# Attention probabilities transposed in quarters of 32 rows, value products in four parts of 32 queries

## The chip, the cores and the metric

The kernel runs on 1 core of one Trainium2 chip. The metric is the device time of one execution in microseconds (us). Each kernel is run several times; the median counts. A profiled execution is one further run, recorded by the hardware profiler. Engines are named as in the profile: PE is TensorE's matmul, PEld its weight load, DVE is VectorE, ACT ScalarE, POOL GpSimd, SP SyncE.

## The reference

64 items of 128 rows and 384 columns pass through two layers of a graph convolution, then through one transformer block. The change lies in that block's attention, which works on each item alone:

```python
# b = 64 items, n = 128 rows, d = 384, h = 8 heads, dh = 48; all float32
q, k, v = split_heads(x @ wq + bq), split_heads(x @ wk + bk), split_heads(x @ wv + bv)
scores = einsum('bhqd,bhkd->bhqk', q, k) * dh ** -0.5 + attn_bias[:, None]
attn = softmax(scores, axis=-1)
ctx = einsum('bhij,bhjd->bhid', attn, v)
attn_out = ctx.transpose(0, 2, 1, 3).reshape(b, n, d) @ wo + bo
x = rmsnorm(x + attn_out); x = rmsnorm(x + silu(x @ w1 + b1) @ w2 + b2)
```

## The kernel before

Three phases follow each other: the graph convolution, the attention (`phase_attention`) and the feed-forward. Products of wide matrices are done in three passes of a shorter float32 form (`three_passes`, high and low parts); the score and value products and all transposes work on float32 itself. In the trace a float32 product is two pairs of a weight load and a matmul, a transpose is one pair.

The attention is a hand-written software pipeline. Every engine runs its own list of steps, `step(n)` for n from 0 to 67, and the engines meet by semaphores. In step n PE does, in this order:

1. `scores(n)`: for both halves w of the heads (W = 2) and four heads t (T = 4) the products of queries and keys, 32 rows deep, on four row tiles of the array (L1415, L1418). The output `p_sp[:, t, 0, w, :]` lies in bank t.
2. the value products of item n-2 (L1463): for each head two products of 64 queries, on two column tiles, from `pT_sb` (transposed probabilities, the weights) and `v_sb` (the moving operand, 49 columns: 48 values and a column of ones that gives the softmax's sum), into `p_c`.
3. three input transposes of item n+8 (L1435) and three context transposes of item n-3 (L1475).
4. the probability transposes of item n-1 (L1486), 8 of 128x128, one a head, into `p_sp[:, t, 1, w, :]`. They wait for the logits of item n (L1482) and the exponentials of item n-1 (L1483), since `p_sp`'s four banks are shared with the scores.
5. a projection of queries or keys for the next group of four items (L1152 to L1154), the values of item n+4, the output product of item n-3 (waits for `cT_lo`), and in every other step a second projection.

DVE turns the scores into logits (L1319), with the bias added, and takes the row maxima; ACT computes the exponentials (L1251) into `prob` and copies the transposed probabilities of all four banks to `pT_sb` in one instruction of 128x1024 (L1298). DVE divides `p_c` by its sums (L1356, L1358) into `context`. Steps 1 to 64 transpose probabilities, steps 2 to 65 multiply values, and the projections for a next group exist up to step 59.

Of the kernel before, what the change touches and what calls it, by code (L numbers as in the profile page):

```python
# [1007 lines left out]
def phase_attention(nc, ident, exponent, x_ring, x2_out, s_x1_in, x1_stores, s_x2_in, s_store, x1, adj, w_split,  # L1008
# [9 lines left out]
    T = 4  # L1018
    W = H // T
    VC = DH + 1  # L1020
# [4 lines left out]
    with ExitStack() as ctx:  # L1025
        def sb(name, shape, dt=F32):
            return ctx.enter_context(nc.sbuf_tensor(name, shape, dt))
# [17 lines left out]
        v_sb = [sb(f"b_v{s}", [128, H, VC]) for s in range(PERIOD)]  # L1045
        prob = [sb(f"b_prob{p}", [128, W, T, S]) for p in range(2)]
        neg_max = [sb(f"b_neg_max{p}", [128, W * T]) for p in range(2)]
        r_sum = sb("b_r_sum", [128, H])
        pT_sb = sb("b_pT_sb", [128, T, W, S])
# [10 lines left out]
        p_sp = ctx.enter_context(nc.psum_tensor("b_p_sp", [128, T, 2, W, S], F32))  # L1060
        p_qk = ctx.enter_context(nc.psum_tensor("b_p_qk", [128, NT], F32))
        p_c = ctx.enter_context(nc.psum_tensor("b_p_c", [128, 512], F32))
# [49 lines left out]
        def wait(eng, s, value):  # L1112
            if not isinstance(value, int) or value > 0:
                eng.wait_ge(s, value)
# [4 lines left out]
        def t_bank(j):  # L1119
            if j.static and j.no < PERIOD:  # L1120
                return (p_o, p_c, score_bank(0), score_bank(1))[j.no - GB][:, 0:D]
            return p_x[:, 0:D]

        def v_bank(j):
            if j.static and 0 < j.no < GB:
                return (p_qk, score_bank(2), score_bank(3))[j.no - 1][:, 0:D]
            return p_x[:, 0:D]
# [4 lines left out]
        def lead_items():  # L1132
            return [Item(0, b) for b in range(GB)]
# [5 lines left out]
        def next_group(n):  # L1139

            return n.over(GB) + 1

        def group_exists(n):
            return not n.static or 0 <= next_group(n) < n_batch // GB

        def prods_before(n, p):
            return next_group(n) * N_PROD + p

        def three_passes(eng, out, a, b, start, stop):
            a_hi, a_lo = a  # L1150
            b_hi, b_lo = b
            eng.matmul(out, a_hi, b_hi, start=start, stop=False)  # L1152
            eng.matmul(out, a_hi, b_lo, start=False, stop=False)
            return eng.matmul(out, a_lo, b_hi, start=False, stop=stop)  # L1154
# [14 lines left out]
        with nc.Block() as block:  # L1169
# [233 lines left out]
            @block.tensor  # L1403
            def _(pe):
                def scores(n):
                    pe.wait_ge(s_qk_sb, (n.over(GB) + 1) * N_PROD)

                    wait(pe, s_pT_sb, n.no - 1)
                    wait(pe, s_logit, n.no * W)
                    c = slice(n.sub * S, (n.sub + 1) * S)  # L1410
                    q, k = q_sb[n.par], k_sb[n.par]
                    for w in range(W):
                        for t in range(T):
                            r = slice(32 * t, 32 * t + 32)
                            pe.matmul(p_sp[:, t, 0, w, :], q[r, w, c], k[r, w, c], start=True, stop=False)  # L1415
                        for t in range(T):
                            r = slice(32 * t, 32 * t + 32)
                            mm = pe.matmul(p_sp[:, t, 0, w, :], q[r, W, c], k[r, W + w, c], start=False, stop=True)  # L1418
                    mm.then_inc(s_sc, 1)

                def product(n, p):
                    wait(pe, s_qk_sb, prods_before(n, p))
                    to = (n.over(GB) + 1) if n.static else n.off // GB + 1
                    a, c = divmod(p, KC)
                    hi, lo = ((wq_hi, wq_lo), (wk_hi, wk_lo))[a]
                    c = slice(c * 128, (c + 1) * 128)
                    for k in range(KC):
                        mm = three_passes(pe, p_qk[:, :], (hi[:, k, c], lo[:, k, c]),
                                          (xT_hi[to % 2][:, k, :], xT_lo[to % 2][:, k, :]), k == 0, k == KC - 1)
                    mm.then_inc(s_qk, 1)  # L1430

                def input_transposes(j):
                    pe.wait_ge(s_x[j.off % XR], j.over(XR) * 16)
                    for k in range(KC):
                        mm = pe.transpose(t_bank(j)[:, k * 128:(k + 1) * 128], x_in[j.off % XR][:, k * 128:(k + 1) * 128],  # L1435
                                          ident[:, :])
                    mm.then_inc(s_t, 1)

                def value_product(j):
                    c = slice(j.sub * S, (j.sub + 1) * S)  # L1440
                    for k in range(KC):
                        mm = three_passes(pe, v_bank(j), (xT_hi[j.par][:, k, c], xT_lo[j.par][:, k, c]),
                                          (wv_hi[:, k, :], wv_lo[:, k, :]), k == 0, k == KC - 1)
                    mm.then_inc(s_v, 1)

                def step(n):
                    if n.no == 0:
                        pe.wait_ge(s_t_lo, PERIOD)
                        pe.wait_ge(s_v_sb, GB)
                    if n.exists:  # L1450
                        scores(n)
                    j = n.plus(-2)
                    if j.exists:

                        pe.wait_ge(s_pT_sb, j.no + 1)
                        pe.wait_ge(s_v_sb, j.no + 1)
                        wait(pe, s_cn, j.no)
                        for w in range(W):
                            for t in range(T):
                                h = w * T + t  # L1460
                                for half in range(2):
                                    r = slice(half * (S // 2), (half + 1) * (S // 2))
                                    mm = pe.matmul(p_c[r, h * VC:(h + 1) * VC], pT_sb[:, t, w, r], v_sb[j.slot][:, h, :],  # L1463
                                                   start=True, stop=True)
                        mm.then_inc(s_c, 1)
                    j = n.plus(8)
                    if j.exists:
                        pe.wait_ge(s_v_sb, n.plus(3).no + 1)
                        input_transposes(j)
                    j = n.plus(-3)  # L1470
                    if j.exists:
                        pe.wait_ge(s_cn, j.no + 1)
                        wait(pe, s_y, j.no)
                        for k in range(KC):
                            mm = pe.transpose(p_o[:, k * 128:(k + 1) * 128],  # L1475
                                              context[j.odd][:, k * 128:(k + 1) * 128], ident[:, :])
                        mm.then_inc(s_cT, 1)
                    j = n.plus(-1)
                    if j.exists:

                        if n.exists:
                            pe.wait_ge(s_logit, (n.no + 1) * W)  # L1482
                        pe.wait_ge(s_exp, (j.no + 1) * W)  # L1483
                        for w in range(W):
                            for t in range(T):
                                mm = pe.transpose(p_sp[:, t, 1, w, :], prob[j.odd][:, w, t, :], ident[:, :])  # L1486
                        mm.then_inc(s_pT, 1)
                    if group_exists(n):
                        pe.wait_ge(s_t_lo, next_group(n) * GB + GB)
                        product(n, FIRST_PROD[n.sub])  # L1490
                    j = n.plus(4)
                    if j.exists:

                        late = n.plus(8)
                        pe.wait_ge(s_t_lo, late.no + 1 if late.exists else n_batch)
                        value_product(j)
                    j = n.plus(-3)
                    if j.exists:
                        pe.wait_ge(s_cT_lo, j.no + 1)
                        for k in range(KC):  # L1500
                            c = slice(k * 128, (k + 1) * 128)
                            mm = three_passes(pe, p_o[:, 0:D], (cT_hi[:, c], cT_lo[:, c]),
                                              (wo_hi[:, k, :], wo_lo[:, k, :]), k == 0, k == KC - 1)
                        mm.then_inc(s_o, 1)
                    if group_exists(n) and n.sub in SECOND_PROD:
                        product(n, SECOND_PROD[n.sub])

                for l in lead_items():
                    value_product(l)
                    input_transposes(l.plus(GB))  # L1510
                steps(step)


# [524 lines left out]
```

## Time and profile before

| | us |
|---|---|
| median of 3 runs | 2401.21 (2398.57 to 2405.30) |
| the profiled execution | 2405.14 |
| its span, first to last instruction | 2403.4 |
| PE busy | 2344.8 (98%) |
| PE weight loads busy | 2133.4 (89%) |
| DVE busy | 1508.3 (63%) |
| ACT busy | 1129.5 (47%) |
| POOL busy | 1068.1 (44%) |

A row of the profile names a line of the kernel, the engine, the operation, what it writes and reads by the program's names, and shapes as partitions x elements; "128*64" ahead of a shape is the array's tile in rows and columns. Matmuls are pipelined, so that the busy time of a group is shorter than the sum of its members, and the pace of a group is read from starts, not from the time of one. "issue" is time in which an engine waited for nothing that the profile shows.

### The profile page before, as it was taken

Reading aid. Unit: us, or ns where it says so; the run is one execution under the profiler, and the core shown is the slowest. Engines: PE = TensorE matmul, PEld = TensorE weight load, DVE = VectorE, ACT = ScalarE, POOL = GpSimd, SP = SyncE. Lnnn points to the kernel's source line nnn. Section 1 sums busy time; section 2 is a strip of 40 time slices with the busy share of each in tenths; the row PEclk is TensorE's granted clock in tenths of the full one; section 3 lists DMA queues with packets and bytes.
Section 4 is the critical chain, followed back from the end, with each engine's and each line's share of the span. In section 5 each row is a group of like instructions: output and inputs, shape, how many; then the busy total and the mean of one; then the engine's idle time right before and its main releaser. Section 6 shows DMA issues by size and latency. Waiting matters only on the chain. (4 is left out here: it accounts for less than half of the span.)

```text
span 2403.4 us, 47018 instructions
## 1 busy us (share of the span) xinstructions
PE 2344.8 (98%) x15904; PEld 2133.4 (89%) x15904; DVE 1508.3 (63%) x3759; ACT 1129.5 (47%) x2678; POOL 1068.1 (44%) x1201
## 2 busy tenths in 40 slices
PE   7999999999999999999999999799999999999997
PEld 6899999999999988988989998689999999999996
DVE  7777777777777764555555555645555555555555
ACT  5665656565656654555555555522222222222222
POOL 4866666666666740222222222323333433333434
PEclk9999999999999999999999999999999999999999
DMA  4111111111111122222222222321111111111110
GB/s 156 52 46 53 45 53 45 53 45 53 45 53 45 50 69 64 67 67 67 66 65 65 65 64 67 100 92 53 40 40 52 48 44 52 39 39 56 46 44 27
DMA packets 107162, 137.68 MB, mean 57 GB/s; under 512 B 12448, under 2 KB 103840, under 8 KB 107040
## 3 DMA queue, kind: packets, MB, share of 16 engines
q1 hardware_dynamic: 107040, 136.04, 17.9%
q8 instruction: 78, 1.28, 0.2%
q14 instruction: 44, 0.36, 0.0%
HBM read 98.25 MB, written 37.75 MB: 57 GB/s over the span
## 5 line engine op out<-in xcount | busy, mean ns | idle before, releaser
L1744 ACT ACTIVATE c_hid<-c_p_f,c_b_col 128x512 f32<-128x512 f32 x192 | 132.4, 690 | 510.0 <-PE c_p_f L1883 504.1
L1790 DVE CAST c_hid_hi<-c_hid 128x512 fp32r<-128x512 f32 x192 | 103.8, 540 | 317.1 <-ACT c_hid L1744 317.1
L1900 PE MATMUL c_p_f<-c_w_hi,c_hid_hi 128*128 128x384 f32 x768 | 258.8, 337 | 4.3 <-DVE c_hid_lo L1792 4.3
L443 POOL TENSOR_TENSOR a_hlr_lo<-a_hlr,a_hlr_hi 128x384 fp32r<-128x384 f32 x256 | 257.0, 1026 | 12.4 <-ACT a_hlr_hi L572 12.4
L1901 PE MATMUL c_p_f<-c_w_lo,c_hid_hi 128*128 128x384 f32 x768 | 258.3, 336 | 0.0
L1902 PE MATMUL c_p_f<-c_w_hi,c_hid_lo 128*128 128x384 f32 x768 | 258.1, 336 | 0.0
L1881 PE MATMUL c_p_f<-c_xT_hi,k_w_hi 128*128 128x512 f32 x576 | 231.6, 402 | 1.2 <-DVE c_xT_lo L1776 1.2
L1692 POOL TENSOR_TENSOR c_r_rms<-c_mean_sq,k_exponent 128x1 f32<-128x1 f32 x64 | 49.2, 769 | 405.4 <-DVE c_mean_sq L1809 405.4
L1883 PE MATMUL c_p_f<-c_xT_hi,k_w_lo 128*128 128x512 f32 x576 | 227.6, 395 | 0.0
L1882 PE MATMUL c_p_f<-c_xT_lo,k_w_hi 128*128 128x512 f32 x576 | 226.5, 393 | 0.0
L450 POOL TENSOR_TENSOR a_rstd<-a_var,k_exponent 128x1 f32<-128x1 f32 x128 | 70.3, 550 | 257.0 <-ACT a_normed L579 255.9
L1792 DVE TENSOR_TENSOR c_hid_lo<-c_hid,c_hid_hi 128x512 fp32r<-128x512 f32 x192 | 158.2, 824 | 6.6
L1251 ACT ACTIVATE b_prob<-b_prob,b_neg_max 128x128 f32<-128x128 f32 x512 | 162.0, 391 | 0.7 <-DVE b_neg_max L1325 0.7
L1237 POOL TENSOR_TENSOR b_r_rms<-b_mean_sq,k_exponent 128x1 f32<-128x1 f32 x64 | 35.2, 551 | 280.1 <-DVE b_mean_sq L1372 280.1
L1900 PEld LDWEIGHTS c_p_f<-c_w_hi,c_hid_hi 128*128 128x128 f32 x768 | 144.7, 188 | 13.0 <-DVE c_hid_lo L1792 5.4
L572 ACT ACTIVATE a_hlr_hi<-a_hlr 128x768 fp32r<-128x768 f32 x128 | 107.6, 841 | 96.5 <-DVE a_hlr L755 96.2
L1901 PEld LDWEIGHTS c_p_f<-c_w_lo,c_hid_hi 128*128 128x128 f32 x768 | 144.7, 188 | 8.3
L1319 DVE SCALAR_TENSOR_TENSOR b_prob<-b_p_sp,b_adj_in 128x512 f32<-128x512 f32 x128 | 82.4, 686 | 99.4 <-PE b_p_sp L1418 75.3
L1902 PEld LDWEIGHTS c_p_f<-c_w_hi,c_hid_lo 128*128 128x128 f32 x768 | 144.6, 188 | 0.0
L1241 POOL TENSOR_TENSOR k_x_out<-b_z,b_rows 128x384 f32<-128x384 f32 x64 | 65.3, 1021 | 154.2 <-DVE b_z L1381 154.2
L1883 PEld LDWEIGHTS c_p_f<-c_xT_hi,k_w_lo 128*128 128x128 f32 x576 | 108.7, 189 | 23.9
L1881 PEld LDWEIGHTS c_p_f<-c_xT_hi,k_w_hi 128*128 128x128 f32 x576 | 108.8, 189 | 18.0 <-DVE c_xT_lo L1776 1.6
(298 smaller groups left out, 7060.7 us busy)
## 6 DMA issues: line engine op xcount, KB each, us to landing
x_scratch<-k_x_out SPq DMA_DIRECT2D x128, 192.0 KB, 2.1
c_x_in<-x_scratch SPq DMA_DIRECT2D x32, 768.0 KB, 4.6
a_xT_in<-in_x_T_dram SPq DMA_DIRECT2D x64, 192.0 KB, 2.4
k_x_ring<-in_x_dram SPq DMA_DIRECT2D x64, 192.0 KB, 2.9
k_x_ring<-x_scratch SPq DMA_DIRECT2D x64, 192.0 KB, 2.5
b_x_res<-x_scratch SPq DMA_DIRECT2D x64, 192.0 KB, 2.8
out_dram<-c_o_out SPq DMA_DIRECT2D x64, 192.0 KB, 1.9
a_adj_in<-in_adj_dram SPq DMA_DIRECT2D x64, 64.0 KB, 1.8
```

The source lines that it names most:

```text
L443: pool.tensor_tensor(hlr_lo[:, m, :], hlr[:, m, :], hlr_hi[:, m, :].bitcast(F32), ALU.subtract).then_inc(done, 1)
L572: act.activation(hlr_hi[:, :, :], hlr[:, :, :], ACT.Copy).then_inc(s_hlr_hi, 1)
L1251: e = act.activation(prob[n.odd][:, w, t, :], prob[n.odd][:, w, t, :], ACT.Exp, bias=neg_max[n.odd][:, w * T + t:w * T + t + 1])
L1744: act.activation(hid[:, :], p_f1[par][:, :], ACT.Silu, bias=b1_col[:, f:f + 1]).then_inc(s_silu, 1)
L1790: dve.tensor_copy(hid_hi[par][:, :], hid[:, :]).then_inc(s_hid_hi, 1)
L1792: dve.tensor_tensor(hid_lo[par][:, :], hid[:, :], hid_hi[par][:, :].bitcast(F32), ALU.subtract).then_inc(s_hid_lo, 1)
L1881: pe.matmul(p_f1[par][:, :], w1_hi[:, k, c], xT_hi[p][:, k, :], start=(k == 0), stop=False)
L1882: pe.matmul(p_f1[par][:, :], w1_hi[:, k, c], xT_lo[p][:, k, :], start=False, stop=False)
L1883: mm = pe.matmul(p_f1[par][:, :], w1_lo[:, k, c], xT_hi[p][:, k, :], start=False, stop=(k == KC - 1))
L1900: pe.matmul(p_f2[b][:, 0:D], hid_hi[par][:, c], w2_hi[:, f, :], start=(f == 0), stop=False)
L1901: pe.matmul(p_f2[b][:, 0:D], hid_hi[par][:, c], w2_lo[:, f, :], start=False, stop=False)
L1902: mm = pe.matmul(p_f2[b][:, 0:D], hid_lo[par][:, c], w2_hi[:, f, :], start=False, stop=(f == FC - 1))
```

## The change

The probability transposes are done by quarters of 32 rows: for each head four transposes of 32x128, with the 32x32 block of the identity at the same partitions. The output of quarter `part` is 128 x 32 and goes to bank `part`, at columns 32t to 32t+31 of half w. So a bank holds a quarter of the rows of four heads, where it held all rows of one head. The value products follow that layout: four products of 32 queries for each head, on four column tiles, in place of two products of 64. The waits, the copy to `pT_sb` and all other engines' instructions are as before.

```diff
-                                for half in range(2):
-                                    r = slice(half * (S // 2), (half + 1) * (S // 2))
-                                    mm = pe.matmul(p_c[r, h * VC:(h + 1) * VC], pT_sb[:, t, w, r], v_sb[j.slot][:, h, :],
+                                for part in range(T):
+                                    r = slice(32 * part, 32 * part + 32)
+                                    mm = pe.matmul(p_c[r, h * VC:(h + 1) * VC], pT_sb[:, part, w, 32 * t:32 * t + 32],
+                                                   v_sb[j.slot][:, h, :],
                                                    start=True, stop=True)
...
-                                mm = pe.transpose(p_sp[:, t, 1, w, :], prob[j.odd][:, w, t, :], ident[:, :])
+                                for part in range(T):
+                                    r = slice(32 * part, 32 * part + 32)
+                                    mm = pe.transpose(p_sp[:, part, 1, w, 32 * t:32 * t + 32], prob[j.odd][r, w, t, :],
+                                                      ident[r, r])
```

## Rows read from the trace of the kernel before

**Rows 1.** The page: busy time by engine; PE's granted clock in 40 slices.
```profile
PE 2344.8 (98%) x15904; PEld 2133.4 (89%) x15904; DVE 1508.3 (63%) x3759; ACT 1129.5 (47%) x2678; POOL 1068.1 (44%) x1201
...
PEclk9999999999999999999999999999999999999999
```

**Rows 2.** Busy time in the attention's stretch; columns in the first line.
```profile
core 0: us, PE busy (x) PEld busy (x) DVE busy (x) ACT busy (x) POOL busy (x), PEclk, DMA share, GB/s
...
898.00:1500.00 602.00, 597.92 (x6382) 537.13 (x6381) 336.36 (x695) 345.01 (x861) 143.29 (x166) 0.99 0.22 67
```

**Rows 3.** Waits of PE's weight loads: total us, times, longest.
```profile
PEld b_p_sp L1415 <- issue: 22.2, 64, 3.3
...
PEld b_p_o L1152 <- DVE b_cT_lo L1368: 9.4, 7, 1.5
...
PEld b_p_sp L1486 <- DVE b_prob L1319: 3.3, 11, 1.2
```

**Rows 4.** Groups by shape, 898 to 1558: busy us, mean ns | idle before.
```profile
L1463 PE MATMUL b_p_c<-b_v,b_pT_sb 128*64 128x49 f32 x2048 | 72.9, 224 | 0.0
L1486 PE MATMUL b_p_sp<-k_ident,b_prob 128*128 128x128 f32 x512 | 67.0, 274 | 1.0 <-DVE b_prob L1319 1.0
...
L1463 PEld LDWEIGHTS b_p_c<-b_v,b_pT_sb 128*64 128x64 f32 x2048 | 64.9, 138 | 8.0 <-issue 0.5
L1486 PEld LDWEIGHTS b_p_sp<-k_ident,b_prob 128*128 128x128 f32 x512 | 57.3, 140 | 3.3 <-DVE b_prob L1319 3.3
...
L1415 PEld LDWEIGHTS b_p_sp<-b_k,b_q 32*128 32x128 f32 x512 | 20.2, 185 | 9.4 <-issue 9.4
```

**Rows 5.** Timeline of PE, 1107.25 to 1111.6: start us, us, what.
```profile
1107.30 0.34 PE L1154 MATMUL b_p_o<-k_wo_hi,b_cT_lo 128*128 128x384 f32 x1
...
1108.11 0.40 PE L1415 MATMUL b_p_sp<-b_k,b_q 32*128 32x128 f32 x8
1108.34 0.40 PE L1418 MATMUL b_p_sp<-b_k,b_q 32*128 32x128 f32 x8
1108.67 1.14 PE L1463 MATMUL b_p_c<-b_v,b_pT_sb 128*64 128x49 f32 x32
...
1110.45 1.04 PE L1486 MATMUL b_p_sp<-k_ident,b_prob 128*128 128x128 f32 x8
```

**Rows 6.** Timeline of PE's weight loads in the same step.
```profile
1107.56 0.31 PEld L1415 LDWEIGHTS b_p_sp<-b_k,b_q 32*128 32x128 f32 x8 [0.25 <-issue]
...
1108.66 1.01 PEld L1463 LDWEIGHTS b_p_c<-b_v,b_pT_sb 128*64 128x64 f32 x32
1109.73 0.31 PEld L1435 LDWEIGHTS b_p_x<-k_ident,k_x_ring 128*128 128x128 f32 x3
...
1111.32 0.19 PEld L1153 LDWEIGHTS b_p_qk<-k_wide_lo,k_wq_hi 128*128 128x128 f32 x1
```

**Rows 7.** Timeline of PE, 1108.44 to 1108.48: one round of scores.
```profile
1108.22 0.29 PE L1415 MATMUL b_p_sp<-b_k,b_q 32*128 32x128 f32 x4
```

**Rows 8.** Stretches, value products alone: us, PE busy (x), PEld busy (x).
```profile
1108.66:1109.07 0.41, 0.40 (x14) 0.41 (x15) 1.00 0.00 0
1108.66:1109.32 0.66, 0.65 (x22) 0.66 (x24) 1.00 0.26 93
```

**Rows 9.** Waits of PE's sequencer in 10 ns from 1109.07, 1109.19, 1109.32.
```profile
L1433 PEldq EVENT_SEMAPHORE  x1: 51/51/51, 1109.1 to 1109.1; - x1
...
L1114 PEldq EVENT_SEMAPHORE  x1: 51/51/51, 1109.2 to 1109.2; - x1
...
L1483 PEldq EVENT_SEMAPHORE  x1: 51/51/51, 1109.3 to 1109.3; - x1
```

**Rows 10.** Timeline, all engines: logits and the transposes behind them.
```profile
1108.90 1.29 DVE L1319 SCALAR_TENSOR_TENSOR b_prob<-b_p_sp,b_adj_in 128x512 f32<-128x512 f32 x2 [0.60 <-PE b_p_sp L1418]
...
1110.34 0.90 PEld L1486 LDWEIGHTS b_p_sp<-k_ident,b_prob 128*128 128x128 f32 x8
```

## The prediction

> **What bounds the kernel now.** I read the page first: TensorE (PE) is busy 98% of the span and its granted clock stays at the upper of its two levels, 2.4 GHz, in all 40 slices [rows 1]. The stretches then give the stage of the change: in the attention, from 898 to 1500 us, PE is busy 597.9 of 602 us, DVE 336, ACT 345 [rows 2]. The waits of the weight loads confirm it: in 64 steps PE stands still mainly ahead of the score products, 22.2 us by "issue", that is for nothing on another engine; for the logits it waits 3.3 us in 11 steps, and 9.4 us in 7 late steps for `cT_lo` [rows 3]. So in the 58 steps that have both the value products and a projection behind them (steps 2 to 59), what the change adds or takes on PE is added or taken in the result, unless the logits come in between.
>
> The groups by shape tell what is touched: 2048 pairs (a load and a matmul) of value products, 32 a step, since each fp32 product is two pairs, and 512 pairs of transposes, 8 a step [rows 4]. The timeline of one step then gives the pace [rows 5, 6]. Four score pairs start within 0.02 us on four row tiles (0.29 us for four, where eight take 0.40) [rows 7], and the eights start 0.223 us apart, so a round of four takes 0.111 us. The 32 value pairs take 1.14 us with 0.222 for the last: 0.92 us for 16 rounds of two column tiles, 0.058 us each behind the first. Eight transposes take 1.04 us, so (1.04 - 0.273)/7 = 0.110 us each.
>
> **What a round costs.** A matmul streams its moving columns: 128 fp32 columns take 0.107 us, 0.84 ns a column, by the transposes; 49 columns then take 0.041. A load of 128 fp32 columns lasts 185 ns in the scores, of 64 columns 138, of 128 columns in a transpose 140 [rows 4]: about 0.8 ns a column in a product, half that in a transpose. The first two loads of a stage agree: the second four of the scores load 0.11 us after the first, while the three input transposes' loads (0.31 us with 0.140 for the last) leave 0.17 - 0.11 = 0.06 for the first [rows 6]. So today a value round (0.058) is bound by the load of 64 columns (0.053), a transpose (0.110) by its 128 moving columns.
>
> **Product half.** The change makes 64 pairs a step of 32, in rounds of four column tiles. In the array a round is then bound by the 0.041 stream: with the 0.004 us that other rounds add, 0.045, and 16 rounds take 0.72 in place of 0.92. From the first load to the next stage's load it is 1.07 us now (1108.66 to 1109.73) [rows 6], of which 0.15 lie behind the last matmul's start; then 16 x 0.045 + 0.17 = 0.89, a gain of 0.18.
>
> But the pairs must also be handed to the array. PE's sequencer reaches the wait of L1433 behind all 64 value instructions at 1109.07 us; by then 15 loads and 14 matmuls had started, so it is 35 ahead [rows 8]. The next two waits come 0.125 us apart, each 0.051 long, with three transposes, six instructions, in between [rows 9]: (0.125 - 0.051)/6 = 12.3 ns an instruction, and the lead falls meanwhile (at L1483, 76 instructions in, 24 loads and 22 matmuls have started, so 30 are held) [rows 8]. I take 12.3 ns. The upper end is 14 ns, since the sequencer kept up with the scores and value products, 29 instructions in the 0.41 us of [rows 8]; the lower end is an array that is never starved, as inside a round, where four pairs start in 0.02 us [rows 7]. With 35 of 128 instructions handed over when the first load starts, 93 x 12.3 = 1.14 us pass before the last one, and 0.15 behind it: 1.29, against 1.07 now, **+0.22 us a step**. Ends: -0.18 (array) and 93 x 14 + 150 = 1.45, +0.38.
>
> The Trainium skill, "TensorE: Matmul & The Clock Gate", section "Wait - 56ns, not 53.3ns?", states that matmuls start no closer than about 25 ns however few columns they have. Two instructions at my row's 12.3 ns are 24.6, but the start of four within 20 ns speaks against it as a limit of the array. As a limit of every pair it would give rival 3.
>
> **Transpose half.** 32 pairs take the place of 8, in 8 rounds of four row tiles; each still loads 128 columns (of 32 rows) but streams 32, 0.027 us. Bound by the load, a round is 0.053 + 0.005 = 0.058. Row tiles are another mode than the transposes ahead and the projection behind, so two changes of mode are added. One costs 0.09 to 0.11 us beyond the stream: scores to values 1108.47 (the last eight's 1108.34 + 0.40 - 0.27) to 1108.66 less 0.107, and values to transposes 0.15 less 0.041 [rows 5, 6]; I take 0.10, and the first load is no longer hidden. From the start of the last context transpose (1110.34, where the load behind it begins) to that of the projection (1111.32, where its second load begins) there are now 0.98 us [rows 6, 10]. After: 0.107 stream + 0.10 drain + 0.057 load + 7 x 0.058 + 0.02 + 0.027 stream + 0.10 drain + 0.107 load of the projection = 0.92, **-0.06 us**. Ends: -0.08 with changes of mode at 0.09, and +0.36 with the loads at the pace of the scores (rival 2). Of its 64 instructions 35 are queued during the six transposes ahead; 29 x 12.3 = 0.36 us is less than the rounds take.
>
> **Waits and cover.** No wait is added. The transposes wait for the logits: DVE ends them at 1108.90 + 1.29 = 1110.19 and the load starts 0.15 later [rows 10], so some is spare; PE comes later by the 0.22 of the products and the drain, so this wait gets looser. ACT's copy of the four banks keeps its size; it begins late by as much as the last transpose, and what it feeds (the value products a step later) is over 5 us away. In the last steps, without projections, PE waits for `cT_lo` anyway, 9.4 us in 7 steps [rows 3], which covers 0.2 in most; I add 0.4 for the rest.
>
> **Sum.** 58 x (0.22 - 0.06) = 9.3, with these 0.4 it is 9.7 us. The profiled execution takes 2405.1 us (span 2403.4 and 1.7 around it): 2414.8 on its footing. The median of the three runs is 3.9 lower, 2401.2, so I forecast **2411**, +0.4%.
>
> **Rivals.**
> Rival 1, faster: the sequencer is not the limit. Then a step gains 0.18 + 0.06 = 0.24, 58 x 0.24 = 14, 2387. It decides at the price of an instruction: with 93 of them the halves cancel at (1.07 + 0.06 - 0.15)/93 = 10.5 ns. For it: the 125 ns between the waits may hold more than the 51 ns recorded. Against: the lead falls there. 16%. Between 9.5 and 11.5 ns the result stays within some 6 us of before: 17% more.
> Rival 2, much slower: a row-tile transpose loads as slowly as a row-tile score, so the quarters don't do a quarter of the work. A round is then 0.111: +0.05 for the first load and 7 x 0.053, together +0.42, which turns -0.06 into +0.36; with the products +0.58, 58 x 0.58 = 34, 2435. For it: the scores are the only row tiles in the trace and load for 185 ns. Against: the short load goes with the transpose, not with the full height, since a projection's load, also 128 rows high, takes 0.19 us [rows 6]. 14%; where the sequencer is free as well, -0.18 + 0.36 = +0.18 a step gives my forecast's time for another reason.
> The Trainium skill, same page, section "LDWEIGHTS (loading the stationary operand)", states that a load costs by its columns and not its rows, P/1.2 ns; by it a quarter-row transpose would still load for 107 ns, which is rival 2. The 0.06 us of the first input load speaks against it for transposes.
> Rival 3: every pair costs 25 ns (two instructions at 12.3) with no head start from queued ones, a little below the 28 ns a pair of the scores and the 29 of the values. Values 64 x 0.025 + 0.17 = 1.77 (+0.70), transposes 31 x 0.025 for 7 x 0.058 + 0.02 (+0.35 and -0.06): 58 x 0.99 = 57, 2458. 4%.
>
> **Chances and range.** My forecast 49%, its own range 2407 to 2420 from 11.5 to 14 ns. This kernel's measurement can tell about 0.3%, 7 us, from no change. Slower by more: most of the forecast (0.42), rivals 2 and 3 (0.18): 0.60. Within: 0.07 of the forecast and the 17% around the break-even: 0.24. Faster: rival 1, 0.16. The range leaves out half of rival 1 and rival 3 with the top of rival 2: 2389 to 2437.
>
> **What would show it.** Right: the value products' loads of a step stretch to some 1.2 us, beginning in rounds of four and then evenly, about 25 ns a pair; the transposes of a step last about 0.5 us from load to load, with gaps of 0.1 on both sides; the share of the waits for logits falls. Wrong: value rounds of four at 0.045 to the end (rival 1), transposes in rounds of 0.111 (rival 2), or PE waiting for logits in most steps.

## The result and the profile after

The changed kernel takes 2385.75 us, the median of 5 runs (2385.15 to 2390.96); the kernel before, on the same chip, takes 2402.85, also of 5 (2398.57 to 2407.90). The ratio is 0.9936, with a 95% interval from 0.9925 to 0.9947: 17.1 us, 0.7% faster. The forecast was 2411 and its range ended at 2389, so both the sign and the range missed; 2387 was the price of rival 1, to which I gave 16%. The profiled execution takes 2385.75 us with a span of 2384.0, against 2405.1 and 2403.4 before.

The page of the changed kernel, busy time by engine and PE's granted clock [rows 1]:

```profile
PE 2321.4 (97%) x19488; PEld 2098.0 (88%) x19488; DVE 1510.1 (63%) x3759; ACT 1136.3 (48%) x2678; POOL 1068.0 (45%) x1201
...
PEclk9999999999999999999999999999999999999999
```

The attention's stretch, columns as in [rows 2]:

```profile
898.00:1500.00 602.00, 594.90 (x9928) 519.66 (x9931) 348.81 (x720) 363.53 (x890) 150.16 (x173) 1.00 0.23 69
```

Waits of PE's weight loads: total us, times, longest [rows 3]:

```profile
PEld b_p_sp L1415 <- issue: 22.2, 64, 3.3
PEld b_p_sp L1489 <- DVE b_prob L1319: 14.2, 63, 1.2
PEld b_p_o L1152 <- DVE b_cT_lo L1368: 11.1, 7, 1.9
```

Groups by shape, 898 to 1558 us: busy us, mean ns of one, idle before [rows 4]:

```profile
L1463 PE MATMUL b_p_c<-b_v,b_pT_sb 128*32 128x49 f32 x4096 | 58.5, 208 | 0.0
L1463 PEld LDWEIGHTS b_p_c<-b_v,b_pT_sb 128*32 128x32 f32 x4096 | 49.7, 109 | 8.0 <-issue 0.5
L1489 PE MATMUL b_p_sp<-k_ident,b_prob 32*128 32x32 f32 x2048 | 44.0, 224 | 2.9 <-DVE b_prob L1319 2.9
L1489 PEld LDWEIGHTS b_p_sp<-k_ident,b_prob 32*128 32x128 f32 x2048 | 37.0, 136 | 14.4 <-DVE b_prob L1319 14.2 <-issue 0.2
```

PE is still the bound: 594.9 of 602 us. It has 3584 pairs more and is busy 23 us less. The wait for the logits goes from 3.3 us in 11 steps to 14.2 us in all 63; this row becomes important below. A 9 in the row of the granted clock stands for 90% or more, so it doesn't show that the clock stays at the upper level throughout, as the prediction reads it; both kernels have stretches at the lower level.

The same step 20 as in [rows 5, 6, 10]. Timeline of PE (start us, us, what):

```profile
1098.97 0.50 PE L1415 MATMUL b_p_sp<-b_k,b_q 32*128 32x128 f32 x8
...
1100.08 0.91 PE L1463 MATMUL b_p_c<-b_v,b_pT_sb 128*32 128x49 f32 x64
1100.92 0.55 PE L1435 MATMUL b_p_x<-k_ident,k_x_ring 128*128 128x128 f32 x3
1101.31 0.49 PE L1476 MATMUL b_p_o<-k_ident,b_context 128*128 128x128 f32 x3
1101.73 0.69 PE L1489 MATMUL b_p_sp<-k_ident,b_prob 32*128 32x32 f32 x32
```

Timeline of the weight loads and of DVE in the same step:

```profile
1100.08 0.78 PEld L1463 LDWEIGHTS b_p_c<-b_v,b_pT_sb 128*32 128x32 f32 x64
...
1100.31 1.29 DVE L1319 SCALAR_TENSOR_TENSOR b_prob<-b_p_sp,b_adj_in 128x512 f32<-128x512 f32 x2 [0.60 <-PE b_p_sp L1418]
...
1100.92 0.31 PEld L1435 LDWEIGHTS b_p_x<-k_ident,k_x_ring 128*128 128x128 f32 x3
...
1101.72 0.58 PEld L1489 LDWEIGHTS b_p_sp<-k_ident,b_prob 32*128 32x128 f32 x32 [0.17 <-DVE b_prob L1319]
...
1102.45 0.19 PEld L1153 LDWEIGHTS b_p_qk<-k_wide_lo,k_wq_hi 128*128 128x128 f32 x1
```

Products: 1100.08 to 1100.92 are 0.84 us from load to load, 1.07 before. The 64 pairs take 0.91 with 0.208 for the last, so (0.91 - 0.208)/63 = 11.1 ns a pair, and 0.045 a round of four. Transposes: the last context transpose starts at 1101.31 + 0.49 - 0.275 = 1101.53 (0.275 is the mean of one), the projection's second load at 1102.45: 0.92, and 0.98 before. The 32 pairs take (0.69 - 0.224)/31 = 0.015 each, 0.060 a round of four.

The pace of whole steps: the first score product of step 2 and of step 59, kernel before:

```profile
927.20 0.50 PE L1415 MATMUL b_p_sp<-k_space 32*128 32x128 f32 x8
...
1502.90 0.50 PE L1415 MATMUL b_p_sp<-k_space 32*128 32x128 f32 x8
```

and of the changed kernel:

```profile
923.61 0.50 PE L1415 MATMUL b_p_sp<-k_space 32*128 32x128 f32 x8
...
1483.70 0.50 PE L1415 MATMUL b_p_sp<-k_space 32*128 32x128 f32 x8
```

575.70/57 = 10.100 us a step before, 560.09/57 = 9.826 after: 0.274 less, 15.6 us in 57 steps. The other 3.8 us of the 19.4 between the two spans lie almost wholly ahead of step 2 (its start differs by 3.6), where no products of values have run and the change has touched only the transposes of step 1. Another difference is there, the granted clock. The stretch around these first steps, columns as in [rows 2], first the kernel before, then the changed one:

```profile
890.00:930.00 40.00, 32.55 (x258) 28.14 (x257) 14.42 (x30) 14.95 (x34) 5.10 (x14) 0.87 0.36 106
```

```profile
890.00:930.00 40.00, 32.36 (x356) 27.78 (x355) 16.36 (x33) 17.66 (x40) 4.55 (x13) 0.96 0.36 106
```

40 x (0.96 - 0.87) = 3.6 us, an estimate of what the lower clock costs, is about the whole difference. No run shows that the change brings it about, so these 3.6 of the 19.4 us can't be counted as its gain. Below, "a step" is the mean of steps 2 to 58, read for every kernel in the same way. Outside these steps, runs of different kernels differ by some microseconds with no edit there, so the step is the sharper measure.

### The profile page after: what moved, and what is told of

The parts are those of the page before. It is cut to its first block and busy times, and to the rows that moved or that the text cites. A ratio compares the mean times of both kernels' runs of the same rounds, so it can differ in the third digit from the quotient of the medians.

```text
span 2384.0 us, 54186 instructions
## 1 busy us (share of the span) xinstructions
PE 2321.4 (97%) x19488; PEld 2098.0 (88%) x19488; DVE 1510.1 (63%) x3759; ACT 1136.3 (48%) x2678; POOL 1068.0 (45%) x1201
## 3 DMA queue, kind: packets, MB, share of 16 engines
q1 hardware_dynamic: 107040, 136.04, 18.2%
## 5 line engine op out<-in xcount | busy, mean ns | idle before, releaser
L712 DVE TENSOR_REDUCE a_neg_max<-a_p_lrl 128x1 f32<-128x128 f32 x128 | 37.4, 292 | 139.3 <-PE a_p_lrl L923 139.3
```

## The experiments

Theory A: the array sets the pace, and instructions arrive in time. Theory B: my forecast, 12.3 ns an instruction. C: the gain is that of the quartered transposes.

**1. The products alone.** From the kernel before; the transposes stay 8 of 128x128.

```diff
-for half in range(2):
-    r = slice(half * (S // 2), (half + 1) * (S // 2))
+for part in range(T):
+    r = slice(32 * part, 32 * part + 32)
     mm = pe.matmul(p_c[r, h * VC:(h + 1) * VC], pT_sb[:, t, w, r], v_sb[j.slot][:, h, :], ...)
```

> The products in four parts of 32 queries alone; the probability transposes stay 8 of 128x128. Theory A (the array sets the pace, each instruction is handed over in time): a step loses about 0.226 us between the first value load and the next stage's load, 58 steps, -13 us of 2402.9, so about 2390, ratio 0.9945; a round of four in about 0.044 us. Theory B (what I forecast: 12.3 ns an instruction): +13 us, about 2416. Theory C (the gain of the whole change comes from the quartered transposes, which also put four heads of a quarter into one bank): no change, 2403.

Measured 2397.60 against 2403.21, ratio 0.9976 (0.9967 to 0.9986): B is out by its sign, but A's 2390 isn't there either. A step takes 9.970, only 0.130 less. Step 20, loads and DVE from one timeline:

```profile
1105.33 0.78 PEld L1463 LDWEIGHTS b_p_c<-b_v,b_pT_sb 128*32 128x32 f32 x64
...
1105.57 1.29 DVE L1319 SCALAR_TENSOR_TENSOR b_prob<-b_p_sp,b_adj_in 128x512 f32<-128x512 f32 x2 [0.61 <-PE b_p_sp L1418]
...
1106.17 0.31 PEld L1435 LDWEIGHTS b_p_x<-k_ident,k_x_ring 128*128 128x128 f32 x3
...
1106.91 0.86 PEld L1487 LDWEIGHTS b_p_sp<-k_ident,b_prob 128*128 128x128 f32 x8
```

The products do take 0.84 (1105.33 to 1106.17). But the logits end at 1105.57 + 1.29 = 1106.86, and the load comes 0.05 behind them, where it came 0.15 behind before [rows 10]: the transposes now stand and wait for the logits. The idle time ahead of the group says so for all steps: 10.7 us, where it was 3.3 before [rows 4]. The row names DVE for 5.5 of them:

```profile
L1487 PEld LDWEIGHTS b_p_sp<-k_ident,b_prob 128*128 128x128 f32 x512 | 54.8, 140 | 10.7 <-DVE b_prob L1319 5.5
```

So I formed theory A2: faster products bring PE to the transposes too early, and it stands there about 0.14 us a step longer for the logits. With the quartered transposes PE has a gap of its own there, the change of tile shape, and the same wait runs inside it.

**2. The transposes alone.** From the changed kernel, with products of 64 queries; ScalarE's copy joins the quarters.

```diff
-pT_sb = sb("b_pT_sb", [128, T, W, S])
+pT_sb = sb("b_pT_sb", [128, W, T, S])
...
-act.activation(pT_sb[:, :, :, :].rearrange("p t w s -> p t (w s)"),
-               p_sp[:, :, 1, :, :].rearrange("p t w s -> p t (w s)"), ACT.Copy)
+act.activation(pT_sb[:, :, :, :].rearrange("p w t (a c) -> p a (w t) c", c=32),
+               p_sp[:, :, 1, :, :].rearrange("p a w (t c) -> p a (w t) c", c=32), ACT.Copy)
```

> The quarter transposes alone; the products stay in two halves of 64 queries, and ScalarE's copy puts the quarters back into whole heads (the output of the copy is written in pieces of 32). Theory A: -0.06 us a step from the last context transpose to the projection, 58 steps, about -3.5 us, 2399. Theory B: the same, since 29 instructions behind the queued ones take no longer than the rounds. Theory C: nearly the whole -17 us, 2386. If the copy gets slower, ScalarE has room: no effect on the end.

Measured 2401.12 against 2403.21, ratio 0.9992 (0.9983 to 1.0001); by time alone it can't be told from no change. The step is 0.067 shorter (10.033), 3.8 us in 57 steps, as A and B expected. C is out. The gap ahead of the transposes is there with no logits to wait for:

```profile
1108.73 0.58 PEld L1488 LDWEIGHTS b_p_sp<-k_ident,b_prob 32*128 32x128 f32 x32 [0.17 <-issue]
```

The two halves alone gain 0.130 and 0.067, together 0.197; both at once gain 0.274. The missing 0.077 is what A2 has to explain.

**3. Fewer columns.** The changed kernel with 25 of 49 moving columns; it leaves out 24 value columns of each head.

```diff
-mm = pe.matmul(p_c[r, h * VC:(h + 1) * VC], ..., v_sb[j.slot][:, h, :],
+mm = pe.matmul(p_c[r, h * VC + 24:(h + 1) * VC], ..., v_sb[j.slot][:, h, 24:],
```

> The changed kernel with the value products on the last 25 of 49 columns (24 value columns of each head are left out); 64 pairs a step as before. Theory A: a round of four is then bound by the load of 32 columns, 0.8 ns a column and 0.005, about 0.031 us, in place of 0.044: 16 rounds save 0.2 us a step, 64 steps, about -12 us of 2385.8, so 2374. Rival D (the supply of instructions is what holds a round at 0.044 us, 5.5 ns an instruction): no change, 2386, within 2 us. Theory B at 12.3 ns: no change either.

Measured 2386.30 (2385.62 to 2387.66), ratio 0.9928 (0.9913 to 0.9943). The time alone would speak for D. The timeline, then the waits, say otherwise:

```profile
1101.96 0.75 PE L1463 MATMUL b_p_c<-b_v,b_pT_sb 128*32 128x25 f32 x64
...
1102.64 0.31 PEld L1435 LDWEIGHTS b_p_x<-k_ident,k_x_ring 128*128 128x128 f32 x3
```

```profile
PEld b_p_sp L1489 <- DVE b_prob L1319: 20.4, 63, 1.2
```

The 64 pairs take (0.75 - 0.193)/63 = 8.8 ns each instead of 11.1, and the stage 0.68 us (1101.96 to the next stage's load at 1102.64) instead of 0.84. So at 49 columns neither the supply of instructions nor the load holds a round. But the wait for the logits grows to 20.4 us, and the step is only 0.053 shorter (9.773). What the steps gained, 3.0 us, was given back elsewhere: in three late steps, 2.7 us longer at a mean granted clock of 0.81 (1499 to 1515 us; 1.00 in these steps of the changed kernel), and ahead of step 2, which began 2.9 us later (mean granted clock from 890 to 930 us 0.91, in the changed kernel 0.96). Theory A's round of 0.031 us came out at 0.035.

**4. The price of an instruction.** The kernel before, with the input transposes issued twice.

```diff
-for k in range(KC):
+for k in (0, 1, 2, 0, 1, 2):
     mm = pe.transpose(t_bank(j)[:, k * 128:(k + 1) * 128], ...)
```

> The kernel before with the three input transposes of an item issued twice, so that 12 instructions stand between the sequencer's waits of L1433 and of L1114 in place of 6. Theory B: the second wait comes 0.051 + 12 x 0.0123 = 0.199 us behind the first. Theory A: the 0.125 us are what the wait itself costs, so they stay at 0.125 to 0.14. The time rises by 3 transposes of 0.110 in 64 steps, about 21 us, to 2424; by less, if the transposes of the probabilities now wait less for the logits.

Measured 2421.42, ratio 1.0073 (1.0058 to 1.0088): 18.2 us more, near the forecast. The sequencer's waits from 1103.214, 1103.339 and 1103.464 us, with 12 instructions between the first two and 6 between the others:

```profile
L1433 PEldq EVENT_SEMAPHORE  x1: 51/51/51, 1103.2 to 1103.2; - x1
...
L1114 PEldq EVENT_SEMAPHORE  x1: 51/51/51, 1103.3 to 1103.3; - x1
...
L1483 PEldq EVENT_SEMAPHORE  x1: 51/51/51, 1103.5 to 1103.5; - x1
```

0.125 us both times, and 0.125 is the median of all steps of this kernel and of the kernel before. Theory B wanted 0.199. The time belongs to the waits; the instructions between cost nothing that shows.

**5. Taking the logits out of the way.** The changed kernel with the first projection ahead of the transposes, on PE alone. The next two runs make the same move from experiments 1 and 3.

```diff
+if group_exists(n):
+    pe.wait_ge(s_t_lo, next_group(n) * GB + GB)
+    product(n, FIRST_PROD[n.sub])
 j = n.plus(-1)
 if j.exists:
...
     mm.then_inc(s_pT, 1)
-if group_exists(n):
-    pe.wait_ge(s_t_lo, next_group(n) * GB + GB)
-    product(n, FIRST_PROD[n.sub])
```

> The changed kernel with the first projection of a step ahead of the probability transposes, so that these come some 0.6 us or more behind the logits in steps 1 to 59. The waits for the logits in the changed kernel add to 14.2 us in 63 steps. Theory A2 (they lie in the change of mode, about 0.2 us from the last transpose's start to the next load, and hold nothing up but for a few steps): 2386, within 2 us. Rival E (they are time lost): up to 14 us less, 2372.

> Products in four parts with 128-wide transposes, as in the first experiment, and the first projection ahead of the transposes. Theory A2 (the faster products bring PE to the transposes before the logits are done, and 0.139 us a step of the 0.226 are given back there): the wait is gone, the period falls by the whole 0.226 us against the kernel before, 58 steps, -13 us, about 2390. Rival F (the narrow loads slow something else down): as in the first experiment, 2397.

> The changed kernel with the products on 25 of 49 columns (24 value columns of each head left out) and the first projection ahead of the transposes. Theory A2: the 0.16 us a step that the shorter products save (0.843 to 0.683 us) are no longer given back at the logits: 58 x 0.16 = 9 us less than the changed kernel, about 2376.5. Rival D (the supply of instructions, or the array otherwise, gives no more): 2386.

Measured 2394.73 (ratio 0.9959, 0.9945 to 0.9973), 2400.23 (0.9985, 0.9976 to 0.9994) and 2388.42 (0.9932, 0.9916 to 0.9947). All three miss: the move brought a wait of its own. The scores of every fourth step, in the timeline of the first and of the second of the three:

```profile
1103.50 0.50 PE L1415 MATMUL b_p_sp<-b_k,b_q 32*128 32x128 f32 x8 [0.27 <-ACT b_k L1268]
```

```profile
1104.21 0.50 PE L1415 MATMUL b_p_sp<-b_k,b_q 32*128 32x128 f32 x8 [0.46 <-ACT b_k L1268]
```

ScalarE copies the projections into `b_k`, but only behind the transposed probabilities and half of the exponentials. PE brings the transposes later, so ScalarE comes to the projections late, and scores that need the last keys of a group wait. I hadn't followed ScalarE's queue past the step that I moved. The starts of the scores show that in the second run three of four steps are some 0.22 shorter than before the change (10.93, 8.85 and 10.93 for 11.15, 9.08 and 11.15, around step 20), and the fourth 0.30 longer (9.39 for 9.09).

**6. The same with ScalarE's order mended.** TensorE's order is that of experiment 5, and ScalarE copies the first projection ahead of the transposed probabilities.

```diff
+if group_exists(n):
+    keep_product(n, FIRST_PROD[n.sub])
 j = n.plus(-1)
 if j.exists:
     act.wait_ge(s_pT, j.no + 1)
...
 if n.exists:
     exps(n, 0)
-if group_exists(n):
-    keep_product(n, FIRST_PROD[n.sub])
```

> The changed kernel with the first projection ahead of the probability transposes, as before, and now ScalarE's copy of that projection ahead of its copy of the transposed probabilities and of the exponentials. The first try lost 0.35 us in every fourth step, where the scores waited for the copy into b_k (8.8 us in 15 steps); without that, theory A2 expects the time of the changed kernel, 2386, within 2 us (at best 1.4 less, 0.024 us a step). Rival E: 2372. If the waits for b_k stay: 2394.

> Products in four parts, 128-wide transposes, the first projection ahead of them on TensorE and its copy ahead on ScalarE. In the first try three of four steps were 0.22 us shorter than before the change, and the fourth waited 0.45 us for b_k. Theory A2: all four are 0.22 us shorter, 58 x 0.226 = 13 us, about 2390. Rival F: 2397 or more, as with the products alone.

> The changed kernel with the products on 25 of 49 columns (24 value columns of each head left out), with the order of both engines as in the two runs beside it. Theory A2: 58 x 0.16 = 9 us less than the changed kernel, about 2377. Rival D: 2386.

Measured 2388.39 (ratio 0.9935, 0.9922 to 0.9949), 2391.59 (0.9949, 0.9935 to 0.9962) and 2378.21 (0.9888, 0.9873 to 0.9903): all three within 2.5 us of A2 (the first 0.4 beyond the 2 that I had allowed). First scores of steps 2 and 59 in the second (products in four parts, 128-wide transposes):

```profile
923.55 0.50 PE L1415 MATMUL b_p_sp<-k_space 32*128 32x128 f32 x8
...
1486.32 0.50 PE L1415 MATMUL b_p_sp<-k_space 32*128 32x128 f32 x8
```

and in the third (25 columns):

```profile
926.77 0.50 PE L1415 MATMUL b_p_sp<-k_space 32*128 32x128 f32 x8
...
1478.46 0.50 PE L1415 MATMUL b_p_sp<-k_space 32*128 32x128 f32 x8
```

562.77/57 = 9.873: 0.227 less than before, where the products without the move gave 0.130. That is the whole gain of the product stage, if the new order gains nothing by itself. The kernel before with the new order alone was not run, but the traces tell. Split a step at the first load of the context transposes, in the mean of steps 4 to 55. From the first value load to there it takes 1.348 us before, 1.122 in experiment 1 and 1.122 here; from there to the next step's scores 7.670, 7.756 and 7.663. So the new order took off at most about 0.007 by itself, and what experiment 1 lost, it lost behind the products, at the logits. 551.69/57 = 9.679: 0.147 less than the changed kernel, and 0.157 less than the first run here, which has the same order; the shorter products save 0.16. The first takes 9.836, as the changed kernel does (9.826): there the waits for the logits, 14.2 us by the profile, cost next to nothing, since they lie in the gap that PE has anyway. Rivals D, E and F are out.

**7. A change of mode.** The changed kernel with the value products behind the input transposes.

```diff
 if n.exists:
     scores(n)
+j = n.plus(8)
+if j.exists:
+    pe.wait_ge(s_v_sb, n.plus(3).no + 1)
+    input_transposes(j)
 j = n.plus(-2)
...
     mm.then_inc(s_c, 1)
-j = n.plus(8)
-if j.exists:
-    pe.wait_ge(s_v_sb, n.plus(3).no + 1)
-    input_transposes(j)
```

> The changed kernel with the value products behind the input transposes instead of ahead of them: one change of the array's tile shape more in a step (score rows, whole, columns, whole, rows, whole), and nothing else on PE is more or less. At 0.10 us for a change, +0.10 us in 56 steps, about +6 us, 2392; with the load behind it no longer hidden up to +0.15 and 2394. If changes of mode are free and the gaps are waits for the logits: 2386.

Measured 2399.55, ratio 0.9985 (0.9976 to 0.9995), 5.6 above the upper end by time. A step takes 9.971, 0.145 more than in the changed kernel, near the upper end: the change of shape and the load that it leaves uncovered. The row of the waits, 9.6/56 = 0.17 us each, with no other engine named:

```profile
PEld b_p_c L1467 <- issue: 9.6, 56, 0.3
```

57 x 0.145 = 8.3 us; the median is 13.8 above the changed kernel's. The rest lies outside these steps and goes with a lower granted clock: step 2 begins 3.8 us later, at 0.87 from 890 to 930 us where the changed kernel has 0.96, and from 1490 to 1525 us it is 0.95 where the changed kernel has 1.00. Whether the edit brings that about isn't shown.

**8. Halves in place of quarters.** Sixteen pairs on two row tiles of 64.

```diff
-for part in range(T):
-    r = slice(32 * part, 32 * part + 32)
-    mm = pe.transpose(p_sp[:, part, 1, w, 32 * t:32 * t + 32], prob[j.odd][r, w, t, :], ident[r, r])
+for half in range(2):
+    r = slice(64 * half, 64 * half + 64)
+    c = slice(64 * (t % 2), 64 * (t % 2) + 64)
+    mm = pe.transpose(p_sp[:, 2 * half + t // 2, 1, w, c], prob[j.odd][r, w, t, :], ident[r, r])
...
-pT_sb[:, part, w, 32 * t:32 * t + 32]
+pT_sb[:, 2 * (part // 2) + t // 2, w, 64 * (t % 2) + 32 * (part % 2):64 * (t % 2) + 32 * (part % 2) + 32]
```

> The changed kernel with the probability transposes in halves of 64 rows (16 pairs on two row tiles, two banks for a half) in place of quarters; the products stay in four parts. If the load of 128 columns bounds a round (0.057 us), 8 rounds of two take what 8 rounds of four take: 2386, within 2 us; if four loads in a round hold it at 0.062 and two do not, up to 8 x 0.005 us a step less, 2 us: 2384. If the hand-over of instructions counted (32 fewer a step at 12.3 ns, 0.39 us), up to 20 us less.

Measured 2392.58, ratio 0.9953 (0.9939 to 0.9967): by time all three forecasts miss. The step takes 9.852, 0.026 more than with quarters, 1.5 us in 57 steps, and so within the 2 us of the first forecast. The rest of the 6.8 us lies outside: step 2 begins 5.4 us later, with a mean granted clock of 0.83 from 890 to 930 us (0.96 with quarters). PE's group, 44.0 us with quarters:

```profile
L1490 PE MATMUL b_p_sp<-k_ident,b_prob 64*128 64x64 f32 x1024 | 45.5, 229 | 2.9 <-DVE b_prob L1319 2.9
```

Half as many instructions, and no gain: their number isn't the price. No version here with the whole computation is faster than the changed kernel; the nearest, experiment 6's first, has the same ratio within its interval.

## Why the prediction was wrong, and where it was right

**The step that failed** is in the product half: "(0.125 - 0.051)/6 = 12.3 ns an instruction". I took the time between two of the sequencer's waits for the price of the six instructions between them. With twelve between them it is 0.125 as well (experiment 4). The forecast put 1.14 us between the first and the last of the 128 instructions; in the changed kernel the array starts them all within 0.70 us, 5.6 ns each (11.1 a pair), and in experiment 3 within 0.56, 4.4 each (8.8 a pair). Some of them waited at the array already when the first one started, so these are not prices of the hand-over. Experiment 3 gives an upper bound for that. In step 20 the sequencer left its wait ahead of the value products at 1101.204 + 0.051 us and reached the one behind them, L1433, at 1102.461: 1.21 us for all 128, at most 9.4 ns each, while my break-even was 10.5. The head start of 35 wasn't shown either: [rows 8] counts it at 1109.07, 0.41 us behind the first load. The lower bound that I had beside the price, four pairs within 0.02 us [rows 7], was nearer, since it shows instructions and not waits, though only their starts in the array. The falling lead, my argument against rival 1, goes with the waits too: two of these gaps take 0.25 us, in which the array started 17 instructions and the sequencer passed on 12 [rows 8, 9]. The Trainium skill, "Perfetto Trace Analysis", section "Sequencer-only Instruction (DRAIN, etc)", states that the profile records only the execution of such an instruction, and that fetching, decoding and the semaphore's push lie outside. By that, the 0.074 us beside the recorded 0.051 needn't be other instructions at all, and experiment 4 agrees: 0.125 at 6 and at 12. What the 0.125 consist of (there are two waits in the code at each of these places) isn't shown.

**The rest of the product half** was nearly right. In the array I priced a round at 0.045 and the stage at 0.89; they are 0.045 and 0.84. The 0.05 lie in the starts (0.70 where I had 0.72) and in the end of the stage: I put 0.17 behind them, and it is 0.14. That the moving columns bound a round of 49, and not the load or the hand-over, is shown by experiment 3.

**The transpose half** was right: -0.06 forecast, -0.06 measured (0.98 to 0.92; -0.067 in the step of experiment 2). A round is 0.060 where I had 0.058, and the gap around a change of mode nearly as I had it: 0.19 from the last whole transpose's start to the first row-tile load (1101.53 to 1101.72), where 0.107 + 0.10 stood in the sum. Rival 2 is out: four row-tile loads of 128 columns go in 0.060, not 0.111. The Trainium skill's rule that a load costs P/1.2 ns by its columns ("TensorE: Matmul & The Clock Gate", section "LDWEIGHTS (loading the stationary operand)") gives 0.107 for each; the trace disagrees for these transposes. Rival 3, one start per 25 ns, is out with 11.1 ns a pair.

**Waits and cover** held a second mistake, hidden by the first. I wrote that the wait for the logits gets looser, since PE comes later. PE came 0.23 earlier, and of the 0.15 behind the logits about 0.10 was spare. In experiment 1 the load of the transposes comes 0.14 later behind the load of the context transposes than before (0.480 for 0.342 in the mean of steps 4 to 58). Of that the 128-wide transposes got back about 0.045 (from their first load to the projection's second it takes 0.93 in experiment 1 and 0.98 before [rows 6, 10]); why they are quicker behind a wait isn't shown. In the changed kernel the quarters put a change of mode, 0.19 us from start to load, at the very place of the wait, and only about 0.02 is still waited for (0.543 from load to load, and 0.527 in experiment 2). 0.14 - 0.045 - 0.02 is the missing 0.077, within 0.002. The 14.2 us in the row of waits are this gap under another name. So rival 1 had the products right, but that its plain sum of 0.18 and 0.06 came near was luck: with the products alone, 0.10 of the 0.227 that the stage gains is lost again in the step. The sign that the prediction named for being wrong, PE waiting for logits in most steps, is there in 63 steps and costs almost nothing.

**`cT_lo`** behaved as thought: 9.4 to 11.1 us in 7 late steps; what the products save there is waited for instead.

## What to carry to other kernels

Price an instruction by a stretch in which instructions run and nothing waits; the time between two semaphore waits is first the cost of the waits, and one kernel with twice as many instructions between them tells the two apart. When a stage on the bounding engine gets shorter, compare the gain with the slack of the next wait behind it (here 0.23 against 0.10) before adding up gains; two edits can be worth more together than apart, because one brings the gap in which the other's wait is hidden. And when a step moves past another on one engine, go through the queue of the engine that serves both: ScalarE's order turned a move that should have gained into a loss.

## What the runs showed of the hardware

Pairs of a load and a matmul on four column tiles were sustained at 11.1 ns with 49 fp32 columns and 8.8 with 25, far closer than I thought they could be handed over. Four fp32 transposes of 32-row quarters, each with a load of 128 columns, take 0.060 us a round, while fp32 score products on the same row tiles take 0.111 a round. From one of PE's places with two waits to the next pass 0.125 us, with 6 instructions between them and with 12. One more change of the array's shape cost 0.145 us a step, with the load behind it uncovered. Late in the attention, in steps without projections, the granted clock was 1.00 (2.4 GHz) in the changed kernel and 0.81 on average over 16 us in experiment 3, part of them at the lower level of 1.2 GHz, with PE busy about three quarters of the time in both (from 1499 to 1515 us); what decides between them isn't shown. Ahead of step 2, between 890 and 930 us, the mean granted clock was 0.96 in the changed kernel, 0.87 in the kernel before and 0.83 in experiment 8, and step 2 began the later, the lower it was.
